# Linear attention between two expert layers: scores in 32-row tiles, running state in PSUM, and one engine masking all scores

## The chip, the cores and the metric

One core of one Trainium2 chip runs the whole program. The metric is the device time of one execution in microseconds; the times shown are the median of three runs.

## The reference, cut to what matters

`x` has 8 rows of 1024 tokens of 256 floats. Three layers follow each other:

```
x = x + 0.5 * moe(layernorm(x))
x = x + attention(layernorm(x))
x = x + 0.5 * moe(layernorm(x))
```

`moe` routes each token to its best two of 8 experts (softmax of `x @ wg`, capacity 2T/8 an expert), each expert being `gelu(d @ w_gate) @ w_down` with a hidden width of 1024. `attention` has 16 heads of 16 and no softmax:

```
q, k, v = x @ Wq.T + bq, x @ Wk.T + bk, x @ Wv.T + bv       # by head
scores = einsum(q, k) * tril(ones) * gamma[head] ** position_of_q
out = einsum(scores, v) @ Wo.T + bo
```

## The kernel before, in words

The program has three stages, each a set of five engine programs (SP, GpSimd = POOL, ScalarE = ACT, VectorE = DVE, TensorE = PE) that run their own instruction lists in order and meet at semaphores; a barrier stands between stages. Matmuls of floats are made of three reduced-precision products (`three`, L69 to L71: high x high, low x high, high x low), so each tensor is kept as a high and a low part (`split_low`, L64, makes the low one).

*Expert stages* (`moe`). After routing (one-hot matmuls, L489 to L578) a loop over 8 experts and 4 blocks of 512 slots gathers rows by GpSimd's indirect DMAs (L630), turns them (L774), multiplies up (`f_ps_up`) and down (`f_ps_out`), and scatter-adds (L667). Stage 1 gathers raw rows of x and their mean and rstd, and VectorE normalises them in place (`norm`, L731) ahead of the turn. Stage 2 gathers rows that attention has already normalised, from the table `dispatch_rows`, and skips `norm`.

*Attention* (`attention`). A loop over 8 rows, unrolled for the two blocks of 512 tokens (`b`, parity `s`) in a row, four tiles of 128 tokens (`t`) in a block. Causal attention without softmax is computed in chunks: each tile takes masked scores within its own 128 tokens, plus the product of its queries with a running state of keys times values. For a tile:
- `keys_values`: the keys turned by token (L1260) and the values go to one bank; VectorE adds biases (L1145), GpSimd copies the values into `vx`, each head's 16 columns in a slot of 32 (L998, L999).
- `scores`: for each group of 4 heads, one 128x512 product of keys by expanded queries `qd`. `qd` holds each head's 16 rows of queries in a column block of its own, zeros elsewhere; SP's queue copies them there, 8 DMAs of 32 KB a tile (L957). The four groups go to four PSUM banks (`a_ps_w`). VectorE multiplies three by the causal mask (L1152); ScalarE copies the fourth (L1040) and GpSimd masks it in SBUF (L976).
- `outputs`: the state product (L1287), 16 column tiles 32 wide, one per head (L1292), and the state product of this tile's keys and values (L1297), which VectorE masks by head and adds to `state` (L1169, L1170).
- `result`: the output projection; VectorE adds the residual (`projected`, L1187).

Once a block the next block is normalised by VectorE (L154), turned (L1240), and projected to queries (scaled by gamma's powers, L1136) and keys; the finished block is normalised by ScalarE (L1056, L1060), turned, sent to `dispatch_rows`, and multiplied by the router weights (L162, L1319).

The order of uses of the four banks is written out by hand in `USES`; `use` gives bank and turn, and each bank has a semaphore `full` and one `free`. Scores of a tile are issued well ahead of its outputs:

```python
USES = (["kv0", "s00", "s01", "s02", "s03", "kv1", "s10", "s11", "s12", "s13", "kv2", "y0", "s20", "s21", "s22", "s23",
         "kv3", "y1", "q0", "q1", "k0", "k1", "s30", "s31", "s32", "s33", "y2", "y3"])
```

Of the kernel before, what the change touches and what calls it, by code (L numbers as in the profile page):

```python
# [14 lines left out]
P = 128  # L15
# [16 lines left out]
ROW = D + 4  # L32
# [139 lines left out]
def route_first(nc, c, x, acc, w, w_gate, w_down):  # L172


    with ExitStack() as ctx:
# [13 lines left out]
        ones, wgc = sb("r_ones", [P, P]), sb("r_wgc", [P, KD, 32])  # L189
# [155 lines left out]
def moe(nc, c, w, w_gate, w_down, table, acc, tag, x=None, x_meta=None, w_next=()):  # L345
# [5 lines left out]
    with ExitStack() as ctx:  # L351
# [27 lines left out]
        with ExitStack() as rctx:  # L379
# [48 lines left out]
            def _(sp):  # L428
# [5 lines left out]
                with nc.allow_non_contiguous_dma(reason="a few words for each token"):  # L434
                    if table is None:
                        sp.dma_start(x_meta.rearrange("(t p) w -> p t w", p=P), meta[:]).then_inc(rows_sent, 16)
                    else:
                        sp.dma_start(table[BLK:, D:].rearrange("(t p) w -> p t w", p=P),
                                     meta[:, :, 0:ROW - D]).then_inc(rows_sent, 16)

                        sp.dma_start(table[0:BLK, D:].rearrange("(t p) w -> p t w", p=P),
                                     meta[:, 0:TPB, 0:ROW - D]).then_inc(rows_sent, 16)
                sp.wait_ge(rows_sent, 16 if table is None else 32)

            @block.gpsimd
            def _(pool):
# [3 lines left out]
                sub = nc.gpsimd.tensor_tensor(ex[:], lg, over_e(m[0]), ALU.subtract)  # L450
                if table is None:
                    rstd = c["rstd"][:].rearrange("p n t -> p (n t)")
                    gch.link(sub)
                    sub = nc.gpsimd.tensor_tensor(ex[:], ex[:], rstd.unsqueeze(2).to_broadcast(te), ALU.mult)
                sub.then_inc(ex_in, 1)
                pool.wait_ge(topped, 2)
                sub = nc.gpsimd.tensor_tensor(g2[:], m[1][:], m[0][:], ALU.subtract)
                if table is None:
                    gch.link(sub)
                    sub = nc.gpsimd.tensor_tensor(g2[:], g2[:], rstd, ALU.mult)  # L460
                sub.then_inc(ex_in, 1)
                if table is None:
                    nc.gpsimd.tensor_copy(meta[:, :, 4], c["mean"][:].rearrange("p n t -> p (n t)"))
                    nc.gpsimd.tensor_copy(meta[:, :, 5], rstd)
# [20 lines left out]
            def _(dve):  # L485
# [70 lines left out]
                nc.vector.tensor_scalar(slot_row[:, 0:NCOL], tab[:], -1.0 if table is not None else -1.0 - BLK, 0.0,  # L556
# [152 lines left out]
        def _(dve):  # L709
# [27 lines left out]
            if table is None:  # L737
                norm(0, GATHERS)
# [6 lines left out]
            with dve.Fori(0, E) as e:  # L745
                ch = Count(dve, chain2, per * e + start)
                for j in range(JB):
                    n = JB * e + j
                    for m in range(MF):
# [4 lines left out]
                        if m == TURN - 2 and table is None:  # L754
# [15 lines left out]
        def _(pe):  # L770
# [24 lines left out]
            if table is None:  # L795
# [620 lines left out]
```

## Time and profile before

| | us |
|---|---|
| median of 3 runs (2381.62 to 2384.83) | 2384.53 |
| profiled execution, its own time | 2381.83 |
| its span in the trace | 2380.3 |
| TensorE busy | 2168.9 (91%) |
| VectorE busy | 1457.7 (61%) |
| GpSimd busy | 1174.1 (49%) |
| ScalarE busy | 794.9 (33%) |

Expert stage 1 runs to about 903 us, attention from there to about 1541, expert stage 2 to the end. Busy shares are averages over these stages. A group's row gives its count, total and mean; a row in order of time gives start, length and, in brackets, idle time ahead of it with who ended it. TensorE's matmuls are pipelined, so their cost is the distance between starts and not the length. An fp32 matmul leaves two records, one of the three products (fp32r) one.

### The profile page before, as it was taken

The page shows a single profiled execution, that of the slowest core. Times are in us where ns is not written, and L with a number is a line of the kernel's source. Part 1 is how long each engine was busy: PE and PEld are TensorE (multiplying, and loading weights), DVE is VectorE, ACT ScalarE, POOL GpSimd, SP SyncE. Part 2 cuts the span into 40 slices and gives each one's busy share as a digit, 9 for nine tenths or more (in the row PEclk, how much of TensorE's full clock was granted, in tenths as well). Part 3 has the DMA queues.
Part 4 walks back from the last instruction along what each step waited for, and adds up shares of the span by engine and source line. Part 5 has one row for each costly group of instructions (what it writes and reads, how often), then busy time and mean ns, then how long its engine had stood idle before and what let it go on. Part 6 is the DMA issues. An engine that isn't in the chain of part 4 may idle for free. (4 is left out here: it accounts for less than half of the span.)

```text
span 2380.3 us, 42393 instructions
## 1 busy us (share of the span) xinstructions
PE 2168.9 (91%) x15551; PEld 1885.5 (79%) x15553; DVE 1457.7 (61%) x3098; ACT 794.9 (33%) x1509; POOL 1174.1 (49%) x1149
## 2 busy tenths in 40 slices
PE   5389999999999984999999999739999999999997
PEld 4278989989999973777777777528999998999986
DVE  6756566565665654676776777684545545555554
ACT  4423233232332331333333333342323323323332
POOL 5266666666666663343333433315445444444444
PEclk8789999999999996999999999879999999999998
DMA  8723332433342332232232222332423333233333
GB/s 266 119 66 60 67 79 46 83 79 47 80 80 47 80 45 62 54 81 73 61 86 53 79 74 61 91 23 72 80 47 83 61 66 78 46 80 80 45 79 44
DMA packets 154660, 172.77 MB, mean 73 GB/s; under 512 B 41056, under 2 KB 134496, under 8 KB 154464
## 3 DMA queue, kind: packets, MB, share of 16 engines
q0 software_dynamic: 61760, 97.21, 22.2%
q1 hardware_dynamic: 91888, 64.60, 10.9%
q10 hardware_dynamic: 976, 10.50, 1.4%
q8 instruction: 21, 0.34, 0.1%
q14 instruction: 15, 0.12, 0.0%
HBM read 103.73 MB, written 62.20 MB: 70 GB/s over the span
## 5 line engine op out<-in xcount | busy, mean ns | idle before, releaser
L678 ACT ACTIVATE f_gelu<-f_ps_up 128x512 f32<-128x512 f32 x514 | 307.3, 598 | 974.9 <-PE f_ps_up L71 974.9
L723 DVE CAST f_gh<-f_gelu 128x512 fp32r<-128x512 f32 x514 | 239.0, 465 | 616.9 <-ACT f_gelu L678 613.6
L69 PE MATMUL f_ps_out<-f_wdh,f_gh 128*128 128x256 f32 x2048 | 575.3, 281 | 4.5 <-DVE f_gl L64 4.4
L70 PE MATMUL f_ps_out<-f_wdh,f_gl 128*128 128x256 f32 x2048 | 572.2, 279 | 0.0
L71 PE MATMUL f_ps_out<-f_wdl,f_gh 128*128 128x256 f32 x2048 | 570.8, 279 | 0.0
L69 PE MATMUL f_ps_up<-f_xh,f_wgh 128*128 128x512 f32 x1028 | 412.9, 402 | 6.0 <-DVE f_xl L64 6.0
L69 PEld LDWEIGHTS f_ps_out<-f_wdh,f_gh 128*128 128x128 f32 x2048 | 385.9, 188 | 34.1 <-DVE f_gl L64 12.1
L71 PE MATMUL f_ps_up<-f_xl,f_wgh 128*128 128x512 f32 x1028 | 408.4, 397 | 0.0
L70 PE MATMUL f_ps_up<-f_xh,f_wgl 128*128 128x512 f32 x1028 | 408.3, 397 | 0.0
L70 PEld LDWEIGHTS f_ps_out<-f_wdh,f_gl 128*128 128x128 f32 x2048 | 384.9, 188 | 22.9
L71 PEld LDWEIGHTS f_ps_out<-f_wdl,f_gh 128*128 128x128 f32 x2048 | 385.4, 188 | 0.0
L64 DVE TENSOR_TENSOR f_gl<-f_gelu,f_gh 128x512 fp32r<-128x512 f32 x514 | 357.5, 696 | 17.7
L667 POOL DMA_INDIRECT after_moe<-f_rows,f_idx_acc x128 | 215.3, 1682 | 56.2 <-issue 29.3
L667 POOL DMA_INDIRECT out_rows<-f_rows,f_idx_acc x128 | 209.7, 1638 | 56.7 <-issue 29.3
L71 PEld LDWEIGHTS f_ps_up<-f_xl,f_wgh 128*128 128x128 f32 x1028 | 193.9, 189 | 46.5
L69 PEld LDWEIGHTS f_ps_up<-f_xh,f_wgh 128*128 128x128 f32 x1028 | 193.9, 189 | 31.1 <-DVE f_xl L64 6.8
L70 PEld LDWEIGHTS f_ps_up<-f_xh,f_wgl 128*128 128x128 f32 x1028 | 194.4, 189 | 23.6
L976 POOL TENSOR_TENSOR a_ss<-a_ss,causal 128x512 f32<-128x512 f32 x64 | 81.8, 1278 | 208.2 <-ACT a_ss L1040 208.2
L630 POOL DMA_INDIRECT f_xg<-dispatch_rows,f_idx_row x128 | 128.7, 1005 | 57.7 <-issue 29.9
L630 POOL DMA_INDIRECT f_xg<-in_x,f_idx_row x128 | 127.3, 994 | 57.0 <-issue 29.3
L630 POOL DMA_INDIRECT f_xg<-token_gates,f_idx_row x128 | 129.8, 1014 | 40.5 <-issue 40.5
L663 POOL COPY f_idx_acc<-f_slot_acc 128x4 int32 x64 | 14.2, 221 | 226.7 <-DVE f_rows L718 226.3
(238 smaller groups left out, 3496.8 us busy)
## 6 DMA issues: line engine op xcount, KB each, us to landing
f_wg_raw<-in_w_gate SPq DMA_DIRECT2D x18, 1024.0 KB, 4.9
f_wd_raw<-in_w_down SPq DMA_DIRECT2D x18, 1024.0 KB, 8.7
a_qd<-a_q SPq DMA_DIRECT2D x512, 32.0 KB, 2.0
a_xb<-after_moe POOLq DMA_DIRECT2D x18, 512.0 KB, 4.6
out_rows<-a_x POOLq DMA_DIRECT2D x17, 512.0 KB, 5.1
dispatch_rows<-a_xn POOLq DMA_DIRECT2D x17, 512.0 KB, 3.9
r_x<-in_x SPq DMA_DIRECT2D x16, 512.0 KB, 9.4
f_xg<-in_x,f_idx_row POOLq DMA_INDIRECT x128
```

What stands on the lines that cost most here:

```text
L64: return nc.vector.tensor_tensor(out, full, high.bitcast(F32), ALU.subtract)
L69: nc.tensor.matmul(out, ah, bh, start=first, stop=False)
L70: nc.tensor.matmul(out, al, bh, start=False, stop=False)
L71: return nc.tensor.matmul(out, ah, bl, start=False, stop=final)
L630: nc.gpsimd.indirect_dma_start(xg[s][:, t, cols], None, source, bass.IndirectOffsetOnAxis(ap=idx, axis=0)).then_inc(gathered[s], 16)
L663: nc.gpsimd.tensor_copy(idx_acc[:], slot_acc[:, bass.ds(n * TPB, TPB)]).then_inc(idx_set, 1)
L667: nc.gpsimd.indirect_dma_start(acc, bass.IndirectOffsetOnAxis(ap=idx_acc[:, t:t + 1], axis=0), rows[s][:, t, :], None, compute_op=ALU.add) ...
L678: nc.scalar.activation(g[s][:], ps_up[s][:], ACT.Gelu).then_inc(g_ready, 1)
L723: nc.vector.tensor_copy(gh[s][:], g[s][:]).then_inc(gh_ready, 1)
L976: nc.gpsimd.tensor_tensor(ss[t % 2][:, 12:16, :], ss[t % 2][:, 12:16, :], c["causal"][:].unsqueeze(1).to_broadcast([P, 4, CH]), ALU.mult). ...
```

## The change

Attention is rewritten. In the new one:
- Scores: head pairs. `q2` is copied to `qx` once a block, in 8 DMAs (128 KB each) where even and odd heads of a pair of 16 rows each have a column block of their own. Row group g (partitions 32g to 32g+31, two heads) gives one PSUM bank: for both halves k and the three products, four matmuls of 32 rows, 256 columns.
- VectorE masks all four banks out of PSUM, after one semaphore (`s_done`) for all.
- The work is in slots, 8 a row: slot j issues scores of tile j, then outputs of tile j-1, keys and values of tile j+1, and the result of tile j-1. Tile 64, behind the last, is computed too, on rows that aren't used.
- The running state is accumulated by TensorE in PSUM (`ps_st`) over a row; VectorE masks it by head into SBUF (one instruction where there were two).
- ScalarE normalises the incoming rows (scale and bias in one instruction) and copies keys by token; VectorE writes the values with bias straight into `vx`.
- The finished rows go unnormalised to the output and to `dispatch_rows`; their mean and rstd are kept and used as in expert stage 1: logits with centred weights `wgc`, two more multiplications on GpSimd in routing, `norm` in stage 2's loop.
- SP's queue issues all plain DMAs. The residual rows are read a second time. The block that set things up ahead of the attention block, with its barrier, goes.

In the core of the diff below, the five `slot` functions are those of SP, GpSimd, ScalarE, VectorE and TensorE, in that order; the first `scores` is VectorE's, the second TensorE's.

```diff
-ROW = D + 4
+ROW = D + MW
...
-                sub = nc.gpsimd.tensor_tensor(ex[:], lg, over_e(m[0]), ALU.subtract)
-                if table is None:
...
+                gch.link(nc.gpsimd.tensor_tensor(ex[:], lg, over_e(m[0]), ALU.subtract))
+                nc.gpsimd.tensor_tensor(ex[:], ex[:], rstd.unsqueeze(2).to_broadcast(te), ALU.mult).then_inc(ex_in, 1)
...
-            if table is None:
-                norm(0, GATHERS)
+            norm(0, GATHERS)
...
-                        if m == TURN - 2 and table is None:
+                        if m == TURN - 2:
                             norm(1 - j % 2, GATHERS * (2 * e + (j + 1) // 2 + 1))
...
+            def expand_queries(b, s):
+                sp.wait_ge(ql_ready, b + 1)
+                for h in range(HH):
+                    rows = slice(h * HD, (h + 1) * HD)
+                    sp.dma_start(qx[s][rows, :, :, h % 2, :].bitcast(F32), q2[rows].bitcast(F32)).then_inc(qx_in[s], 16)
+
+            def slot(r, j):
+                q, b, s, t = place(r, j)
+                if t == 0:
+
+                    sp.wait_ge(x2_ready, q + 1)
+                    sp.dma_start(ov[b - 1], x2[1 - s][:]).then_inc(x2_out[1 - s], 16)
+                    sp.dma_start(tv[b - 1], x2[1 - s][:]).then_inc(x2_out[1 - s], 16)
+                    load_residual(b + 1, 1 - s)
+                if t == 1:
+                    expand_queries(b + 1, 1 - s)
+                if t == 3:
+                    sp.wait_ge(xn_ready, 2 * b + 6)
+                    load_x(b + 4, s)
...
+            def slot(r, j):
+                q, b, s, t = place(r, j)
+                if t == 1:
+                    add_bias(1 - s, turns(r, j // TPB + 1))
+                if t >= 2:
+                    low_keys(b + 1, 1 - s, t - 2)
...
+            def slot(r, j, first=False):
+                q, b, s, t = place(r, j)
+                if t == 0:
+                    turned(b + 1, 1 - s)
+                if t == 3:
+                    by_expert(b - 1)
+                if not first:
+                    heads(q - 1, (j - 1) % 2)
+                keys_by_token(q + 1, (j + 1) % NV)
+                if t == 0:
+                    high_queries(b + 1, 1 - s)
+                    root(b + 2)
+                if t == 1:
+                    keys(b + 1, 1 - s, 0)
+                    normalised(b + 2, s, 0)
+                if t == 2:
+                    rows3(b - 1)
+                    keys(b + 1, 1 - s, 1)
+                if t == 3:
+                    normalised(b + 2, s, 1)
...
+            def scores(q, p):
+                dve.wait_ge(s_done, q + 1)
+                for g in range(NSUB):
+                    nc.vector.tensor_tensor(ss[p][:, g].rearrange("p k e i -> p (k e) i"),
+                                            ps_w[g][:].rearrange("p (h i) -> p h i", h=2 * KD),
+                                            c["causal"][:].unsqueeze(1).to_broadcast([P, 2 * KD, CH]),
+                                            ALU.mult).then_inc(ss_dve, 1)
...
+            def running_state(r, i):
+
+                dve.wait_ge(st_done, (NR - 1) * r + i + 1)
+                nc.vector.tensor_tensor(state[i % 2][:], ps_st[:], c["head_mask"][:].unsqueeze(1).to_broadcast([P, KD, P]),
+                                        ALU.mult).then_inc(st_ready, 1)
...
+            def slot(ch, r, j, first=False):
+                q, b, s, t = place(r, j)
+                if t == 1:
+                    roots_in(ch, b + 2)
+                if j >= 2 and not first:
+                    running_state(r, j - 2)
+                scores(q, j % 2)
+                if t == 0:
+                    turned(b + 1, 1 - s)
+                if not first:
+                    heads(q - 1, (j - 1) % 2)
+                values(q + 1, (j + 1) % NV)
+                if t == 0:
+                    queries(b + 1, 1 - s)
+                if t == 1:
+                    low_queries(b + 1, 1 - s)
+                if not first:
+                    projected(ch, r, j - 1)
+                if t == 2:
+                    statistics_in(1 - s, turns(r, j // TPB + 3))
+                if t == 3:
+                    variances_in(ch, 1 - s, turns(r, j // TPB + 3))
+                    logits_out(b - 1)
...
+            def scores(r, j, first):
+
+                q, b, s, t = place(r, j)
+                pe.wait_ge(vx_ready, q + 1)
+                pe.wait_ge(kd_ready, q + 1)
+                if not first:
+                    pe.wait_ge(x2_ready, q)
+                if t == 0:
+                    pe.wait_ge(kl_ready, 2 * b + 2)
+                    pe.wait_ge(qx_in[s], 16 * HH * turns(r, j // TPB))
+                if t == 1:
+                    pe.wait_ge(q_taken, 2 * b + 4)
+                if t >= 2:
+                    pe.wait_ge(kt_ready, 2 * b + 1 + t)
                 pos = slice(t * CH, (t + 1) * CH)
                 for k in range(KD):
+                    for n, (keys_of, part) in enumerate(((kh, 0), (kl, 0), (kh, 1))):
+                        for g in range(NSUB):
+                            rows = slice(32 * g, 32 * g + 32)
+                            last = nc.tensor.matmul(ps_w[g][:, k * 2 * CH:(k + 1) * 2 * CH], keys_of[s][rows, k, pos],
+                                                    qx[s][rows, part, k, :, pos], start=(n == 0), stop=(n == 2),
+                                                    skip_group_check=True)
+                last.then_inc(s_done, 1)
...
+            def slot(r, j, first=False):
+                q, b, s, t = place(r, j)
+                nxt = (j + 1) // TPB % 2
+                scores(r, j, first)
+                if not first:
+                    if t == 3:
+                        pe.wait_ge(lt_ready, b + 1)
+                    if t == 0:
+                        pe.wait_ge(lg_ready, b)
+                    outputs(r, j - 1)
+                pe.wait_ge(ss_dve, NSUB * q + 2)
+                if t == 3:
+                    pe.wait_ge(kt_ready, 2 * b + 4)
+                keys_by_token(nxt, (j + 1) % TPB, (j + 1) % NV)
+                values(nxt, (j + 1) % TPB)
+                if t == 0:
+                    pe.wait_ge(xtl_ready, b + 2)
                     for k in range(KD):
+                        pe.wait_ge(ss_dve, NSUB * q + 3 + k)
+                        queries(1 - s, k)
+                if t in (1, 2):
+                    pe.wait_ge(ss_dve, NSUB * q + 2 + t)
+                    keys(1 - s, t - 1)
+                if not first:
+                    result(q - 1, (j - 1) % 2)
+                    if j <= NR - 1:
+                        running_state(j - 1)
+                if t == 1:
+                    pe.wait_ge(x2_ready, TPB * b + 1)
+                    turn(x2[1 - s]).then_inc(t3_done, 1)
+                if t == 2:
+                    pe.wait_ge(xt3_ready, b + 1)
+                    logits_by_expert(nc, c["wgc"], ps_o[:, 2, :], xt3).then_inc(lt_done, 1)
+                if t == 3:
+                    nc.tensor.transpose(ps_o[:, 3, :], lt[:], c["ident"][:]).then_inc(lg_done, 1)
+                    turn_rows(b + 2)
```

## Rows read from the trace of the kernel before

**Rows 1.** The page, busy time of TensorE, share of the span, instructions.
```profile
PE 2168.9 (91%) x15551; PEld 1885.5 (79%) x15553; DVE 1457.7 (61%) x3098; ACT 794.9 (33%) x1509; POOL 1174.1 (49%) x1149
```

**Rows 2.** Windows: stretch, length, busy time by engine, granted clock, DMA share, GB/s.
```profile
700.00:800.00 100.00, 100.00 (x653) 90.32 (x652) 60.50 (x125) 32.08 (x62) 66.40 (x60) 1.00 0.38 80
1100.00:1200.00 100.00, 96.18 (x870) 78.43 (x869) 69.97 (x156) 33.93 (x63) 38.00 (x46) 1.00 0.23 60
1580.00:1600.00 20.00, 9.78 (x74) 6.36 (x72) 17.89 (x36) 9.90 (x9) 0.00 (x0) 0.99 0.24 2
2200.00:2300.00 100.00, 99.98 (x650) 90.18 (x649) 54.04 (x108) 32.64 (x64) 47.77 (x44) 1.00 0.35 65
```

**Rows 3.** TensorE in order of time, attention: start, length, line, output and inputs.
```profile
1211.34 1.03 PE L1240 MATMUL a_ps_t<-ident,a_xn 128*128 128x128 f32 x8
1212.21 0.39 PE L1287 MATMUL a_ps_o<-a_qt,a_state 128*128 128x128 f32 x2
...
1213.52 0.64 PE L1292 MATMUL a_ps_o<-a_ss,a_vx 128*32 128x128 f32 x16
1214.09 0.71 PE L1297 MATMUL a_ps_st<-a_kv 128*128 128x128 f32 x4
1214.64 0.38 PE L1260 MATMUL a_ps_w<-ident,a_kt 128*128 128x128 f32 x2
...
1215.57 0.28 PE L69 MATMUL a_ps_w<-woh,a_oth 128*128 128x256 f32 x1
...
1216.28 0.40 PE L69 MATMUL a_ps_w<-a_xth,wqh 128*128 128x512 f32 x1
...
1221.88 0.40 PE L69 MATMUL a_ps_w<-a_qd,a_kh 128*128 128x512 f32 x1
...
1224.63 0.38 PE L1287 MATMUL a_ps_o<-a_qt,a_state 128*128 128x128 f32 x2
...
1253.20 0.40 PE L69 MATMUL a_ps_w<-a_xth,wqh 128*128 128x512 f32 x1
```

**Rows 4.** Groups of weight loads in 1000 to 1500: count, busy us, mean ns.
```profile
L70 PEld LDWEIGHTS a_ps_w<-a_qd,a_kl 128*128 128x128 f32 x219 | 41.1, 188 | 7.6
L1292 PEld LDWEIGHTS a_ps_o<-a_ss,a_vx 128*32 128x32 f32 x1728 | 41.0, 109 | 13.8 <-issue 2.1 <-POOL a_vx L999 0.4
```

**Rows 5.** Groups of VectorE in 1000 to 1500: count, busy us, mean ns.
```profile
L1187 DVE TENSOR_TENSOR a_x<-a_ps_w,a_xb 128x256 f32<-128x256 f32 x54 | 22.7, 420 | 12.0 <-PE a_ps_w L71 10.8
L1136 DVE SCALAR_TENSOR_TENSOR a_qt<-a_ps_w,a_bq_c,decay 128x512 f32<-128x512 f32 x26 | 19.5, 751 | 21.1 <-PE a_ps_w L71 21.1
L64 DVE TENSOR_TENSOR a_q<-a_qt,a_q 128x1024 fp32r<-128x1024 f32 x14 | 17.2, 1225 | 32.3 <-ACT a_q L1032 32.3
```

**Rows 6.** VectorE, then GpSimd, in order of time.
```profile
1223.48 1.88 DVE L1152 TENSOR_TENSOR a_ss<-a_ps_w,causal 128x512 f32<-128x512 f32 x3
...
1227.85 1.65 DVE L1170 TENSOR_TENSOR a_state<-a_fresh,a_state 128x256 f32<-128x256 f32 x1
...
1226.83 2.38 POOL L983 TENSOR_TENSOR a_kl<-a_kt,a_kh 128x1024 fp32r<-128x1024 f32 x1
```

**Rows 7.** The last result: TensorE's first matmul, VectorE's read of it.
```profile
1528.77 0.39 PE L69 MATMUL a_ps_w<-woh,a_oth 128*128 128x256 f32 x1 [0.51 <-DVE a_otl L64]
...
1529.79 0.42 DVE L1187 TENSOR_TENSOR a_x<-a_ps_w,a_xb 128x256 f32<-128x256 f32 x1 [1.07 <-PE a_ps_w L71]
```

**Rows 8.** The first scores of attention, and its last instruction.
```profile
936.60 0.79 PE L69 MATMUL a_ps_w<-a_qd,a_kh 128*128 128x512 f32 x1 [2.62 <-DMA a_qd<-a_q]
...
1540.75 0.19 DVE L1176 COPY logits<-a_ps_t 128x32 f32<-128x32 f32 x1 [8.57 <-PE a_ps_t L1319]
```

**Rows 9.** DMAs: SP's issue time (min, median, max ns); KB, us to landing.
```profile
L957 SPq DMA_DIRECT2D a_qd<-a_q x512: 585/595/1637, 929.0 to 1507.1; - x171
...
out_rows<-a_x POOLq DMA_DIRECT2D x14, 512.0 KB, 5.1
```

**Rows 10.** The normalisation of gathered rows in expert stage 1.
```profile
L731 DVE TENSOR_SCALAR f_xg<-f_xg 128x256 f32<-128x256 f32 x120 | 42.5, 415 | 0.0
```

More of the change, by code:

```diff
@@ new lines, in _ @@
+            for b in range(2):
+                load_x(b, b)
+            with nc.allow_non_contiguous_dma(reason="two columns of biases"):
+                sp.dma_start(bq_c[:], bq.rearrange("(k p) -> p k", p=P)).then_inc(b_in, 16)
+                sp.dma_start(bk_c[:], bk.rearrange("(k p) -> p k", p=P)).then_inc(b_in, 16)
+            sp.dma_start(bv_r[:], bv.unsqueeze(0).to_broadcast([P, D])).then_inc(b_in, 16)
+            sp.dma_start(bo_r[:], bo.unsqueeze(0).to_broadcast([P, D])).then_inc(b_in, 16)
@@ new lines, in _ @@
+            act.wait_ge(b_in, 16 * 4)
+            root(0)
+            for half in range(2):
+                normalised(0, 0, half)
+            turned(0, 0)
+            root(1)
+            for half in range(2):
+                normalised(1, 1, half)
+            high_queries(0, 0)
+            for k in range(KD):
+                keys(0, 0, k)
+            keys_by_token(0, 0)
+            slot(-1, NR, first=True)
+            with act.Fori(0, B) as r:
+                for j in range(1, NR + 1):
+                    slot(r, j)
@@ new lines, in _ @@
+            ch = Count(dve, chain)
+            for b in range(2):
+                statistics_in(b, 1)
+                variances_in(ch, b, 1)
+                if b == 0:
+                    roots_in(ch, 0)
+            turned(0, 0)
+            roots_in(ch, 1)
+            dve.wait_ge(b_in, 16 * 4)
+            queries(0, 0)
+            low_queries(0, 0)
+            statistics_in(0, 2)
+            variances_in(ch, 0, 2)
+            dve.wait_ge(zeroed, 1)
+            values(0, 0)
+            slot(ch, -1, NR, first=True)
@@ L1248, in project, with queries, keys @@
                                  xth[s][:, j, :], xtl[s][:, j, :], j == 0, j == KD - 1)
[L1249 to L1257 removed]
+                return last
+            def queries(s, k):
+                project("q", k, s, 2 + k).then_inc(q_done, 1)
+            def keys(s, k):
+                project("k", k, s, 2 + k).then_inc(k_done, 1)
@@ new lines, in result, with running_state @@
+            def result(q, p):
+                pe.wait_ge(otl_ready, q + 1)
+                pe.wait_ge(kd_ready, q + 3)
+                for k in range(KD):
+                    last = three(nc, ps_w[1][:, 0:D], oth[p][:, k, :], otl[p][:, k, :],
+                                 w_hi["o"][:, k, :], w_lo["o"][:, k, :], k == 0, k == KD - 1)
+                last.then_inc(y_done, 1)
+            def running_state(i):
+                v = i % NV
+                for k in range(KD):
+                    last = nc.tensor.matmul(ps_st[:, k, :], kd[v][:, k * P:(k + 1) * P], vx[v][:, 4 * k:4 * k + 4, 0:4:3, :],
+                                            start=(i == 0 and k == 0), stop=(i == NR - 2 and k == KD - 1),
+                                            skip_group_check=True)
+                last.then_inc(st_done, 1)
@@ new lines, in _ @@
+            turn_rows(0)
+            pe.wait_ge(xtl_ready, 1)
+            for k in range(KD):
+                queries(0, k)
+            for k in range(KD):
+                pe.wait_ge(q_taken, k + 1)
+                keys(0, k)
+            turn_rows(1)
+            pe.wait_ge(kt_ready, 2)
+            keys_by_token(0, 0, 0)
+            values(0, 0)
+            slot(-1, NR, first=True)
+            with pe.Fori(0, B) as r:
+                for j in range(1, NR + 1):
+                    slot(r, j)
```

617 lines of the change are left out of this document (213 added, 404 removed).

## The prediction, written before the changed kernel ran

> **What bounds the kernel now.** I read the page first, then three stages by windows, then the attention loop in order of time on TensorE and VectorE, then its groups by line. The page gives TensorE 91% of the span [rows 1]. The windows show that this is not an average that hides something: both expert stages hold it at 100% and attention at 95 to 97% [rows 2], with the rest of each engine under it. So a change in attention is worth what it takes from the period of a block of 512 tokens there. That period is 36.9 us in the block shown (1216.28 to 1253.20) [rows 3].
>
> The timeline prices TensorE's pieces, each from the start of one row to the start of the next [rows 3]: turning a block 0.87, the outputs of one 128-token tile 1.88, its state product 0.55, its keys by token and values 0.93, its result 0.71, four projections 5.60 (1.40 each), its scores 2.75. A block has four tiles: scores 11.0, outputs 7.5, keys and values 3.7, results 2.8, projections 5.6, state 1.9 (seven of eight tiles), two turns 1.7, router logits 0.7. Together 34.9; about 2 us are waits.
>
> **The change, part by part.** *Scores.* Twelve matmuls of 128 rows and 512 columns become 24 of 32 rows and 256 columns. In total the columns are the same, so everything hangs on whether the four row groups run at once. The trace before has no row tile. Its bounds: one after another, 24 at half of a 512-column start-to-start (2.75/12 = 0.229 us) is 24 x 0.115 = 2.75 us, no gain; four at once is 6 x 0.115 = 0.7. The nearest row is the column tile of the outputs: eight fp32 matmuls recorded as 16 take 0.57 us (1213.52 to 1214.09), 0.036 us a record, where two whole fp32 ones of the same columns take 0.55 [rows 3]. That is four at once. 24 at 0.036 is 0.86; I take S = 0.9 us a tile, and keep 0.7 and 2.75 as ends.
>
> The Trainium skill (TensorE: Matmul & The Clock Gate, Part 3: Packing small matmuls) says that matmuls of different row groups run together, weight loads included, and gives 3.07 times for four of them; by it S would be 2.75 / 3.07 = 0.9, and no run before shows it. The same page (Part 2, LDWEIGHTS) says that a load costs by its columns whatever its rows; the two load rows agree with that slope [rows 4]. It speaks against the change; by it, if loads queue, S would be about 2.6: rival B.
>
> *VectorE.* It masked three banks and now four, at 0.60 us each back to back: three in 1.88 us, of which 0.08 is latency that the next instruction hides [rows 6]. It loses half of the keys-and-values add (512 to 256 columns), the second state add, and the input normalisation (four instructions, to ScalarE). ScalarE loses its score copy and the output normalisation; GpSimd loses its mask and the copies into vx. By durations VectorE has per block: 16 masks 9.7; heads, values, x2, state and statistics, 23.5 instructions of 256 columns at 0.42, 9.9; two low parts 1024 wide at 1.22, 2.4; two query scalings at 0.75, 1.5 [rows 5]; some dozen small ones 2: 25.5 us, below 37. TensorE has 34.9 - 11.0 + 4 x 0.9 = 27.5. Neither total is the period, since the new order hands each tile back and forth.
>
> *The chain of a tile.* Scores of tile q wait for x2 of tile q-2 and free banks; VectorE's heads stand behind all four masks; the result stands behind the heads; x2 stands behind the result; the next scores wait for x2. Counting from the end of the scores: masks 4 x 0.60 + 0.12 = 2.52; heads 0.42 - 0.08 = 0.34, to 2.86, the result from 2.95; its last matmul is read by VectorE 1.02 us after its first starts (1528.77 to 1529.79) [rows 7], so x2 from 3.97 to 4.39; then S and 0.16 of pipeline. A bare tile: 4.6 + S = 5.5 us. TensorE's outputs and keys and values (1.88 + 0.93 = 2.8) just fit beside the masks, its state product beside x2. The four slots of a block add to it:
> - slot 0: the 1024-wide low part of x stands between masks and heads (1.22 - 0.08 = 1.14), then two query projections (2.8) hold the result to 6.5; the query scalings, x2 to 7.8. Slot 8.0 + S.
> - slot 1: VectorE enters late by 0.75 us (statistics 0.6, two small root instructions behind ScalarE, state mask 0.4), and the outputs wait for that state mask. Then TensorE has 0.75 + 1.88 + 0.93 + 1.40 + 0.71 + 0.55 + 0.87 = 7.1. Slot 7.3 + S. The low part of the queries has two SBUF inputs, and such an instruction waited for GpSimd before: 1.65 us instead of 0.42, ending just after GpSimd's 2.38 us one [rows 6]. The residual add lands about there; I add 0.45 (bounds 0 and 1.65).
> - slot 2: 1.88 + 0.93 + 1.40 + 0.71 + 0.55 + 0.6 for logits = 6.1. Slot 6.25 + S.
> - slot 3: TensorE 5.56 + S, but VectorE needs 7.5 (masks 2.5, three of 256 and a statistic 1.7, input statistics, aggregates and logits 2.7, state mask 0.4). Slot 7.5.
>
> Sum 8.0 + 7.3 + 0.45 + 6.25 + 7.5 + 3 x 0.9 = 32.2 us a block. For 16 blocks that is 515 us from the end of the first scores to that of tile 64's.
>
> *Around the loop.* The first scores start at 936.60, behind the expanded queries [rows 8]. The separate block with its barrier goes, but the first expansion still issues eight DMAs at 0.595 us [rows 9], now of 128 KB; I take 934.5 (930 to 940). After the last scores of the extra tile 64: x2 at 7.8, then two stores of 512 KB at 5.1 us [rows 9], beside the last logits: 13.5. End: 934.5 + 1.1 + 515 + 13.5 = 1464. The same point before is 1540.9 [rows 8]. Gain 77 us.
>
> *Expert stage 2.* Gathered rows are now normalised on VectorE, 4 x 0.415 us a block, exactly as stage 1 does [rows 10]. Stage 1 holds TensorE at 100% with it, VectorE at 61 of 100 [rows 2], so inside the loop it costs nothing; uncovered it would be 32 x 1.7 = 53 us. Once, ahead of the first turn, nothing covers it: 1.6 us. GpSimd's two multiplications by rstd and two copies in routing lie beside VectorE's one-hot work; the metadata DMA loses its second part: nothing. Bounds for both, 0 and 4 us.
>
> *Queues.* SP's queue now carries everything: stores wait for x2, the eight query DMAs for the low part in slot 1, x loads for the normalised rows in slot 3. Behind the eight (4.8 us of issue) stands only a load for two blocks on; the queries are needed some 15 us later. Cost nothing; uncovered, 7 us in a block.
>
> Sum against the profiled execution: 2380.3 - 77 + 1.6 = 2305 of span, 2306.5 with its 1.5 outside. The median shown is 2.7 above that execution: **2309 us**.
>
> **Rivals.**
>
> *B, row tiles do not overlap.* Each of the 24 matmuls brings a load of 128 columns. Loads last 0.188 us for 128 columns and 0.109 for 32 [rows 4], 0.82 ns a column, so 24 of 0.105 one after another are 2.5 us. The column tile cannot exclude it: its 16 loads of 32 columns are 0.42 us, within its 0.57. With S = 2.75 the slots are 10.75 + 10.5 + 9.0 + 8.3 = 38.6: 6.4 more a block, 102 in all, 2411 us, **slower** than before. Above S = 1.9 slot 3 too is TensorE's, and from S = 2.4 on the block is at 37.0 and the whole gain gone. For it: every instruction has a load of its own. Against it: different row groups read different partitions. The Trainium skill's rule on load time (same page, Part 2, LDWEIGHTS) stands behind this rival.
> *C, partial overlap.* A round of four costs load plus stream, 6 x 0.22 = 1.3 us: 3 x 0.4 x 16 = 20 us more, 2329.
> *D, VectorE meets GpSimd.* The low queries wait for residual add and low keys, and small instructions of slot 3 too: 1.2 and 0.8 us a block, 32 us, 2341. For it: the 1.65 us instruction.
> *E, the chain is shorter than walked,* the slots bound by VectorE's busy time, 29 us a block with gaps: 51 us less, 2258.
> *F, the clock falls,* since TensorE now pauses in each tile. Against it: the stretch 1580 to 1600 has it busy 9.8 of 20 us at 0.99 of the 2.4 GHz [rows 2]. At the lower level, 1.2 GHz, TensorE's 27.5 us a block would be 55: 23 more, 2677.
> *G, the row order does nothing to the time,* VectorE eating just what TensorE saves, 36.8 us a block: 2383.
>
> **How the numbers follow.** Chances: forecast 0.50, C 0.13, D 0.14, E 0.09, B 0.08, F 0.02, G 0.04. B, half of F and half of G lie above the time before. 0.2% (5 us) is what a measurement of this kernel can tell. Faster 0.86, same 0.03, slower 0.11. The range holds forecast, C, D and most of the way to E: 2268 to 2352.
>
> **What would show it.** Right: score matmuls of 32 rows starting 0.03 to 0.04 us apart, a block period near 32, TensorE idle most behind VectorE's x2 or masks, the clock at 1.00, stage 2 still at 100%. Wrong: starts 0.11 apart (B), a low-query instruction over 2 us (D), a period under 30 (E), TensorE idle behind expanded queries or x loads.

## The result, and the profile after

| | us |
|---|---|
| before, median of 4 runs (2381.62 to 2384.83) | 2383.66 |
| changed, median of 4 runs (2306.38 to 2307.24) | 2306.85 |
| ratio, 95% interval | 0.9679, 0.9662 to 0.9695 |
| span of the changed kernel (forecast 2305) | 2305.5 |

The changed kernel is faster by 3.2%. On a second chip it took 2306.84 against 2382.99. The forecast was 2309.

The page first: busy times by engine, and the granted clock in 40 slices of the span.

```profile
PE 2064.0 (90%) x16381; PEld 1798.4 (78%) x16381; DVE 1472.7 (64%) x3183; ACT 763.4 (33%) x1452; POOL 1036.5 (45%) x928
...
PEclk8789999999999997899999999789999999999998
```

TensorE lost 104.9 us of busy time against [rows 1], yet the span is only 74.8 shorter. The rest became idle time, and the windows say where (stretch, length, busy time by engine, clock, DMA share, GB/s):

```profile
700.00:800.00 100.00, 100.00 (x653) 90.31 (x652) 61.27 (x126) 33.09 (x66) 65.36 (x59) 1.00 0.36 75
1200.00:1300.00 100.00, 89.31 (x1135) 72.62 (x1133) 76.38 (x179) 33.59 (x65) 14.68 (x9) 1.00 0.41 98
2100.00:2200.00 100.00, 99.98 (x655) 90.38 (x654) 60.98 (x128) 34.66 (x69) 46.70 (x42) 1.00 0.34 67
```

The expert stages are as full as in [rows 2]. In attention TensorE went from 96% to 89% and VectorE from 70% to 76%, GpSimd from 38% to 15%, and the clock stayed at 1.00 although TensorE now pauses in each tile. The next view is TensorE in order of time, its scores and what it waited for (in brackets), answering [rows 3] and, in its first row, [rows 8]:

```profile
940.23 0.59 PE L1239 MATMUL a_ps_w<-a_qx,a_kh 32*128 32x256 f32 x4 [8.02 <-DMA a_qx<-a_q]
...
1203.15 0.39 PE L1239 MATMUL a_ps_w<-a_qx,a_kh 32*128 32x256 f32 x4 [0.61 <-DVE a_x L1126]
...
1210.80 0.39 PE L1239 MATMUL a_ps_w<-a_qx,a_kh 32*128 32x256 f32 x4
1211.02 0.29 PE L1239 MATMUL a_ps_w<-a_qx,a_kl 32*128 32x256 f32 x4
1211.13 0.41 PE L1239 MATMUL a_ps_w<-a_qx,a_kh 32*128 32x256 f32 x8
1211.37 0.29 PE L1239 MATMUL a_ps_w<-a_qx,a_kl 32*128 32x256 f32 x4
1211.49 0.29 PE L1239 MATMUL a_ps_w<-a_qx,a_kh 32*128 32x256 f32 x4
1211.71 0.49 PE L1252 MATMUL a_ps_o<-a_qt,a_state 128*128 128x128 f32 x2
...
1217.90 0.39 PE L1239 MATMUL a_ps_w<-a_qx,a_kh 32*128 32x256 f32 x4
...
1224.67 0.39 PE L1239 MATMUL a_ps_w<-a_qx,a_kh 32*128 32x256 f32 x4
...
1226.48 0.49 PE L1252 MATMUL a_ps_o<-a_qt,a_state 128*128 128x128 f32 x2 [0.82 <-DVE a_state L1112]
...
1234.54 0.39 PE L1239 MATMUL a_ps_w<-a_qx,a_kh 32*128 32x256 f32 x4 [0.26 <-DVE a_x L1126]
...
1242.84 0.39 PE L1239 MATMUL a_ps_w<-a_qx,a_kh 32*128 32x256 f32 x4
...
1446.74 0.39 PE L1239 MATMUL a_ps_w<-a_qx,a_kh 32*128 32x256 f32 x4
```

A tile's 24 score matmuls take 1211.71 - 1210.80 = 0.91 us up to the next instruction, S as forecast. That is 0.038 each on average, but they start in rounds of four: 1210.80, 1211.02, then a round every 0.12 us. From 940.23 to 1446.74 there are 16 blocks in 506.5 us, 31.66 each, where the forecast had 32.2. From scores to scores the block shown gives slot 2 7.10, slot 3 6.77, slot 0 9.87, slot 1 8.30. In the first block of a row slot 1 takes 7.65, as there is no state to wait for (1203.15 to 1210.80). Where TensorE waits, 1000 to 1400 (us, times, longest):

```profile
PE a_ps_o L1252 <- DVE a_state L1112: 20.2, 31, 0.8
PE a_ps_w L1263 <- DVE a_ss L1104: 8.1, 7, 1.2
PE a_ps_w L69 <- DVE a_xtl L64: 6.0, 13, 0.5
PE a_ps_w L1239 <- DVE a_x L1126: 5.8, 13, 0.6
```

All four are waits for VectorE, so the chain of a tile sets the period, as the prediction had it. But the largest wait is for the masked running state, where the prediction named x2 or the masks of the scores as what TensorE would wait for most.

### The profile page after: what moved, and what is told of

Its sections match the earlier page's. It is cut to its first block and busy times, and to the rows that moved or that the text cites. A ratio compares the mean times of both kernels' runs of the same rounds, so it can differ in the third digit from the quotient of the medians.

```text
span 2305.5 us, 43333 instructions
## 1 busy us (share of the span) xinstructions
PE 2064.0 (90%) x16381; PEld 1798.4 (78%) x16381; DVE 1472.7 (64%) x3183; ACT 763.4 (33%) x1452; POOL 1036.5 (45%) x928
## 5 line engine op out<-in xcount | busy, mean ns | idle before, releaser
L69 PEld LDWEIGHTS f_ps_out<-f_wdh,f_gh 128*128 128x128 f32 x2048 | 385.8, 188 | 34.5 <-DVE f_gl L64 12.6
L69 PEld LDWEIGHTS f_ps_up<-f_xh,f_wgh 128*128 128x128 f32 x1028 | 193.9, 189 | 30.7 <-DVE f_xl L64 6.5
L940 POOL TENSOR_TENSOR a_xr<-a_xr,a_bo_r 128x1024 f32<-128x1024 f32 x17 | 40.3, 2371 | 339.4 <-DMA a_xr<-after_moe 339.4
L1104 DVE TENSOR_TENSOR a_ss<-a_ps_w,causal 128x512 f32<-128x512 f32 x260 | 161.1, 682 | 17.9 <-PE a_ps_w L1239 17.9
```

What stands on the lines that cost most here:

```text
L69: nc.tensor.matmul(out, ah, bh, start=first, stop=False)
L940: nc.gpsimd.tensor_tensor(xr[s][:], xr[s][:], bo_r[:].unsqueeze(1).to_broadcast([P, TPB, D]), ALU.add).then_inc(xr_ready, 1)
L1104: nc.vector.tensor_tensor(ss[p][:, g].rearrange("p k e i -> p (k e) i"), ps_w[g][:].rearrange("p (h i) -> p h i", h=2 * KD), c["causal"][: ...
```

## The experiments

*The price of the scores, and what makes them cheap.* The first run issues the scores twice; the second changes the order of the row groups; the third keeps 24 matmuls of 256 columns but gives each all 128 rows.

```diff
-                    for n, (keys_of, part) in enumerate(((kh, 0), (kl, 0), (kh, 1))):
+                    for m, (keys_of, part) in enumerate(2 * ((kh, 0), (kl, 0), (kh, 1))):
+                        n = m % 3
```

> The changed kernel with each tile's 24 score matmuls issued twice (the second set starts the sums anew, so the values are the same), S from 0.9 to 1.8 us. My theory, the hand-to-hand chain: three of four slots hold S on their path and slot 3 has cover from VectorE's backlog, so 3 x 0.9 x 16 = 43 us more, 2350. Rival, TensorE sets all four slots: 4 x 0.9 x 16 = 58 more, 2365. Rival, VectorE paces the loop and S is hidden: under 10 us more.

Measured 2355.0 (2354.91 to 2356.09), ratio to before 0.9877 (0.9859 to 0.9894): 48 us over the changed kernel, between the theory's 43 and the rival's 58. But slot by slot it bears out neither. The second set adds 0.72 us to a tile's scores. In the second block of a row slot 2 grew by all of that (7.10 to 7.82), slot 3 by 0.25 (6.78 to 7.03), slot 0 by 0.1 (9.87 to 9.97) and slot 1 not at all (8.29). Of the 48 us, 30 lie in slots 0 and 1 of the blocks with which a row begins. There, in seven of the eight rows, TensorE stood in or ahead of its scores with nothing in the profile to wait for ("issue"), which it never did in the changed kernel's attention; and the page's row of the queue that brings instructions rose from 22 packets (0.36 MB) to 89:

```profile
PE a_ps_w L1240 <- issue: 16.3, 9, 3.2
...
q8 instruction: 89, 1.46, 0.3%
```

So the loop's longer code was most likely loaded anew for each row; that is argued from these two rows, not shown. The total is therefore no price of S. The slots are: a longer S counts in full in one slot of four, where the forecast's sum had it in three. In slots 0 and 1 VectorE comes late to the masks, and S has room there: in slot 0 of the changed kernel the first mask starts 1.67 us behind the start of the scores, which take 0.91.

```diff
-                    for n, (keys_of, part) in enumerate(((kh, 0), (kl, 0), (kh, 1))):
-                        for g in range(NSUB):
+                    for g in range(NSUB):
+                        for n, (keys_of, part) in enumerate(((kh, 0), (kl, 0), (kh, 1))):
```

> The same 24 matmuls in another order: all three products of one 32-row group, then the next group. My theory, that row groups overlap with each other and a group not with itself, starts in order: per half 9 rounds of 0.115 instead of 3, S = 2.1 us, so (3 x 1.2 + 0.4) x 16 = 64 us more, about 2370, with starts alternating between close and 0.115 apart. Rival, small matmuls are cheap in any order: S stays 0.9 and the time 2307. Rival, the order breaks all overlap: S = 2.75 and 2410.

Measured 2307.92 (2306.23 to 2309.22), ratio 0.9681 (0.9664 to 0.9698): nothing. The starts of a tile show why:

```profile
1210.19 0.41 PE L1239 MATMUL a_ps_w<-a_qx,a_kh 32*128 32x256 f32 x4
1210.41 0.30 PE L1239 MATMUL a_ps_w<-a_qx,a_kl 32*128 32x256 f32 x4
```

In the program the first group comes first, with a product of the keys' high part (kh), one of their low part (kl) and another of kh. In the trace four kh start within 0.03 us and four kl follow 0.22 later, the same rounds as in the changed kernel. So the first matmul of each later group starts ahead of the second one of the first group. The theory that neighbours in the queue must differ in row group fell. It left two explanations open, overlap or matmuls that are short by themselves, which the runs on one group and on six in a row tell apart.

```diff
-                            rows = slice(32 * g, 32 * g + 32)
+                            rows = slice(0, P)
```

> The changed kernel with the 24 score matmuls on all 128 rows and 256 columns each (sums over all four groups: the scores are not those of the heads). It prices the rewrite without row tiles, rival B of the prediction. My theory: starts 0.115 apart, S = 2.75, (3 x 1.85 + 1.05) x 16 = 106 us more, 2413, slower than the kernel before. Rival, the rewrite's gain lies mostly in its order and engines: no more than 40 us are lost and it stays faster than before.

Measured 2406.8 (2405.23 to 2408.56), ratio 1.0094 (1.0076 to 1.0113): 0.9% slower than before, and the interval does not hold 1. S is 2.96 us here, the mean block 37.70:

```profile
1205.31 0.72 PE L1239 MATMUL a_ps_w<-a_qx,a_kh 128*128 128x256 f32 x4
...
1208.27 0.39 PE L1252 MATMUL a_ps_o<-a_qt,a_state 128*128 128x128 f32 x2
```

So the rewrite without overlapping row tiles loses 24 us, and with them it gains 77: the S of rival B, forecast at 2411. The total came close while the slots did not: S grew by 2.05, slot 2 by 1.94, slots 0 and 3 by 1.5 each, slot 1 by 0.9 (second block of a row).

*Overlap, or a short matmul?* Every score matmul on rows 0 to 31; then the right rows, but six of one group in a row:

```diff
-                            rows = slice(32 * g, 32 * g + 32)
+                            rows = slice(0, 32)
```

> All 24 score matmuls of a tile read rows 0 to 31 (one row group), in the changed kernel's order; their number, columns, banks and loads are unchanged. Left out: the scores of the heads in the other 96 rows. It settles why the order of the row groups did nothing. Theory O (overlap between different row groups is what makes them cheap, and TensorE looks far enough ahead to find it in either order): with one group only nothing can overlap, S goes from 0.9 to the 2.96 that the 128-row form took, a block to 37.7, the time to about 2407. Rival M (a 32-row, 256-column matmul is short by itself, whichever rows it is on): S stays at 0.9, the time at 2307. Between: the loads overlap but the streams do not, S 1.8, 2355, as with the scores issued twice.

Measured 2477.66 (2475.35 to 2485.11), ratio 1.0404 (1.0382 to 1.0425). The scores of one tile:

```profile
1204.04 0.74 PE L1239 MATMUL a_ps_w<-a_qx,a_kh 32*128 32x256 f32 x4
...
1207.11 0.49 PE L1252 MATMUL a_ps_o<-a_qt,a_state 128*128 128x128 f32 x2
```

Windows of the same kernel: an earlier tile's scores, what came behind them, and a long stretch.

```profile
1182.20:1185.20 3.00, 3.00 (x25) 2.88 (x24) 0.54 (x2) 0.37 (x1) 0.73 (x1) 1.00 0.77 127
1185.20:1188.50 3.30, 3.30 (x37) 2.06 (x36) 2.48 (x4) 0.00 (x0) 0.00 (x0) 0.53 1.01 165
1300.00:1400.00 100.00, 98.04 (x868) 83.30 (x858) 58.89 (x130) 27.25 (x53) 13.83 (x8) 0.87 0.35 79
```

In the first of these views S is 3.07 us: a 32-row matmul takes as long as a 128-row one, and the gain is overlap alone, so rival M (short by itself) fell. The Trainium skill (TensorE: Matmul & The Clock Gate, "Why this matters for your kernels") says that a matmul of 32 rows takes the time of one of 128 and only concurrent tiles gain; the two trace readings, 2.96 and 3.07 for 24, agree. Most of the 71 us beyond the 2407 expected are the clock. Behind the scores of some tiles, 3 us of matmuls that all read rows 0 to 31, TensorE was granted 0.53, near the lower of its two levels (1.2 of 2.4 GHz), though it was busy all the while; over 1300 to 1400 the mean is 0.87. The slots in which the clock stayed at 1.00 add up to 38.3 us a block, near the 37.7 with 128 rows; the mean block took 42.4. The same stretch with 128 rows in each score matmul:

```profile
1300.00:1400.00 100.00, 96.36 (x998) 84.56 (x997) 64.48 (x152) 29.97 (x59) 14.96 (x9) 1.00 0.35 79
```

```diff
-                for k in range(KD):
-                    for n, (keys_of, part) in enumerate(((kh, 0), (kl, 0), (kh, 1))):
-                        for g in range(NSUB):
+                for g in range(NSUB):
+                    for k in range(KD):
+                        for n, (keys_of, part) in enumerate(((kh, 0), (kl, 0), (kh, 1))):
```

> The same 24 matmuls on their own row groups, but all six of one group in a row, then the next group (the earlier order had three in a row and cost nothing). Theory O (overlap found by looking ahead): the look has an end; if it ends before six, S grows toward 4 x 6 x 0.115 = 2.75 and the time toward 2400; if not, 2307. Rival M (short by itself): 2307 whatever the order. Read together with the run on one group: there O and M differ by 100 us.

Measured 2347.26 (2341.79 to 2349.47), ratio 0.9855 (0.9839 to 0.9872): 40 us lost to order alone.

```profile
1203.71 0.38 PE L1239 MATMUL a_ps_w<-a_qx,a_kh 32*128 32x256 f32 x1
1203.94 0.28 PE L1239 MATMUL a_ps_w<-a_qx,a_kl 32*128 32x256 f32 x1
1204.05 0.39 PE L1239 MATMUL a_ps_w<-a_qx,a_kh 32*128 32x256 f32 x3
1204.28 0.28 PE L1239 MATMUL a_ps_w<-a_qx,a_kl 32*128 32x256 f32 x2
1204.40 0.40 PE L1239 MATMUL a_ps_w<-a_qx,a_kh 32*128 32x256 f32 x4
...
1205.65 0.49 PE L1252 MATMUL a_ps_o<-a_qt,a_state 128*128 128x128 f32 x2
```

S is 1.94 us. The counts of neighbouring rows show it building up: one matmul alone twice, then two or three at once and never four, 15 rounds where the changed kernel has 6. If each row group held three matmuls ahead of the shared queue, the next group would start three rounds of 0.117 us later, and S would grow over 0.91 by 3 x 3 x 0.117 = 1.05, to 1.96; with three in a row nothing would be lost. That fits both orders (nine rounds more), but the depth of three is inferred from two runs, not shown.

*Stage 2's normalisation,* left out (stage 2 then works on raw rows):

```diff
-            norm(0, GATHERS)
+            if table is None:
+                norm(0, GATHERS)
...
-                        if m == TURN - 2:
+                        if m == TURN - 2 and table is None:
```

> The changed kernel without the normalisation of gathered rows in expert stage 2 (left out; the gathered rows go raw to the turn). My theory: inside the loop it is hidden, at the start it costs what its four instructions took there, 3.2 us in the trace, so 2303 to 2304. Rival, it also costs in the loop, VectorE being fuller: 2290 or less.

Measured 2305.59 (2304.76 to 2305.96), ratio 0.9669 (0.9652 to 0.9686), 1.3 us under the changed kernel: in 32 blocks the loop pays nothing. The trace gives the price at the start better than the time does: from its first VectorE instruction to the end, stage 2 takes 838.7 us here against 841.4 with the normalisation, but this execution came to stage 2 1.03 us later than the changed kernel's. From the first gather to the first turn it is 1530.25 - 1523.51 = 6.7 us, against 10.1 with it (and 6.8 before, 1600.30 to 1607.12). The changed kernel's four instructions, beside GpSimd, answer [rows 10]:

```profile
1529.29 3.19 DVE L720 TENSOR_SCALAR f_xg<-f_xg 128x256 f32<-128x256 f32 x4 [7.46 <-DMA f_xg<-dispatch_rows,f_slot_row]
1529.36 0.71 POOL L376 TENSOR_TENSOR f_wdl<-f_wd_raw,f_wdh 128x256 fp32r<-128x256 f32 x1
...
1532.53 0.69 PE L762 MATMUL f_ps_in<-ident,f_xg 128*128 128x128 f32 x2 [13.99 <-DVE f_xg L720]
```

GpSimd's subtractions fill these 3.2 us; in the later blocks of stage 2, with none beside them, the four take 1.4 to 1.5 us from start to end. The trace of before had both cases already: 2.96 us beside the same subtractions in the first block of stage 1 (119.95), and 1.38 in the second.

*VectorE's share of the chain.* The state mask, which heads the list of waits, moves from the head of the next slot to right behind `x2`:

```diff
                 nc.vector.tensor_tensor(x2[s][:, t, :], ps_w[1][:, 0:D], xr[s][:, t, :], ALU.add).then_inc(x2_ready, 1)
+                if state_of is not None:
+                    running_state(r, state_of)
...
-                if j >= 2 and not first:
-                    running_state(r, j - 2)
                 scores(q, j % 2)
```

> The state mask moved on VectorE from the head of a slot to right behind x2 of the slot before, ahead of the statistics. TensorE's outputs wait for it in the trace three times a block: 0.82, 0.82 and 0.38 us. My theory: in slot 1 the wait is on TensorE's path (0.82 a block), in slots 0 and 3 the next wait (low part of x, heads) takes it up: 13 us less, 2294. Rival, all of it counts: 2.0 x 16 = 32 us less, 2275. Rival, none, the statistics behind it are as late as it was: 2307.

Measured 2295.47 (2294.62 to 2296.22), ratio 0.963 (0.9617 to 0.9643): 11.4 us less. Slot 1 went from 8.29 to 7.46, but only in the second block of a row, and slot 3 from 6.78 to 6.48 in every block: 8 x 0.83 + 16 x 0.30 = 11.4. The 13 expected had slot 1 in all 16 blocks and nothing in slot 3, so its closeness is partly luck. Slot 0 stayed near 9.84, where a new wait took the old one's place:

```profile
PE a_ps_o L1253 <- DVE logits L1141: 12.6, 13, 1.0
```

Next, the subject of the title: VectorE masks three banks, ScalarE copies the fourth and GpSimd masks it in SBUF.

```diff
+        ND = NSUB - 1
...
-                for g in range(NSUB):
+                for g in range(ND):
...
+                nc.scalar.copy(ss[p][:, NSUB - 1].rearrange("p k e i -> p (k e) i"),
+                               ps_w[NSUB - 1][:].rearrange("p (h i) -> p h i", h=2 * KD)).then_inc(ss_act, 1)
...
+                nc.gpsimd.tensor_tensor(last, last, c["causal"][:].unsqueeze(1).to_broadcast([P, 2 * KD, CH]),
+                                        ALU.mult).then_inc(masked, 1)
```

> VectorE masks three banks; ScalarE copies the fourth and GpSimd masks it in SBUF, as in the kernel before. My theory: VectorE's chain is 0.6 us shorter in each slot, but only slot 0 (behind slot 3's backlog) has it on the path: about 1.06 a block, 17 us less, 2290. Rival, VectorE's masks set every slot: 4 x 0.6 x 16 = 38 less, 2268. Rival, ScalarE's heads and GpSimd's late mask take it back: 2307 or more.

Measured 2297.97 (2296.81 to 2298.43), ratio 0.964 (0.9626 to 0.9653): 8.9 less, about half of what was expected. Only slot 0 shrank (9.87 to 9.27), and slot 1 of a row's second block grew (8.29 to 8.40). The group of VectorE's heads, 1000 to 1400, tells where the rest went, first in the changed kernel:

```profile
L64 DVE TENSOR_TENSOR a_otl<-a_ps_o,a_oth 128x256 fp32r<-128x256 f32 x51 | 21.5, 421 | 3.6 <-ACT a_oth L1002 3.6
```

and then with the fourth mask handed over:

```profile
L64 DVE TENSOR_TENSOR a_otl<-a_ps_o,a_oth 128x256 fp32r<-128x256 f32 x51 | 21.5, 421 | 21.0 <-ACT a_oth L1013 21.0
```

VectorE's idle time ahead of the heads grew by 17.4 us in 51 tiles, 0.34 of the 0.60 us saved in each: it now waits for the outputs and ScalarE's copy of them. Masking the fourth bank on VectorE rather than sharing it cost 9 us, no more.

> Early state mask and shared masks together. My theory: the waits are different ones, so the gains add: 30 us less, 2277. Rival, they take the same wait: no better than the better of the two.

Measured 2284.31 (2283.88 to 2286.75), ratio 0.9584 (0.9571 to 0.9597): 22.5 less, a little over the 20.2 of the two apart: the gains add. They fall short of the 30 us expected because each was smaller than its own forecast (11.4 of 13, 8.9 of 17). The same wait for the logits remains (15.1 us in 14 times, 1000 to 1400). VectorE's statistics of incoming rows stand ahead of them in slot 3, while in slot 0 it idles 0.98 us ahead of the query scalings. So:

```diff
                 values(q + 1, (j + 1) % NV)
+                if t == 0 and not first:
+                    variances_in(ch, s, turns(r, (j - 1) // TPB + 3))
...
                 if t == 3:
-                    variances_in(ch, 1 - s, turns(r, j // TPB + 3))
                     logits_out(b - 1)
```

> The version with the early state mask and three banks on VectorE (2284.3), and with the input rows' second statistics, aggregates and the small addition (0.75 + 0.38 + 0.17 us on VectorE) moved from slot 3 to slot 0, behind the values and ahead of the query scalings, where VectorE stood idle 0.98 us. Theory: slot 0's masks start late because of these instructions (TensorE waits 1.1 us a block there), so about 1.0 to 1.2 us a block comes off slots 3 and 0: 16 to 19 us, 2266 to 2268. Rival 1: the logits, which come from TensorE late in slot 3, are the true wait; then under 5 us. Rival 2: the moved work delays the query scalings by 0.4 us in slot 0, the longest slot: 6 us given back, about 2273.

Measured 2272.36 (2271.56 to 2272.72), ratio 0.9537 (0.9521 to 0.9553): 12.0 less, under the 16 to 19 expected. The block fell from 30.38 to 29.62, all of it in slot 0 (9.40 to 8.65), and the wait for the logits is gone from the list:

```profile
PE a_ps_w L1283 <- DVE a_ss L1121: 8.1, 7, 1.2
PE a_ps_w L1258 <- DVE a_x L1144: 6.1, 14, 0.6
```

The number is rival 2's, its cause is not: the first query scaling came 6.04 us behind the start of the scores, 0.58 earlier than before (6.62), right behind the moved work. The masks limit the gain. They start 1.04 us behind the start of the scores where it was 1.64, and now wait for the scores themselves:

```profile
1088.79 0.40 PE L1258 MATMUL a_ps_w<-a_qx,a_kh 32*128 32x256 f32 x4
...
1089.83 1.89 DVE L1121 TENSOR_TENSOR a_ss<-a_ps_w,causal 128x512 f32<-128x512 f32 x3 [0.67 <-PE a_ps_w L1258]
```

*Ahead of the loop.* A four-element instruction of VectorE took 2.57 us in the changed kernel, beside a fill of GpSimd's:

```profile
909.93 3.52 POOL L962 MEMSET a_qx<- 128x4096 f32 x1
...
910.90 2.57 DVE L1068 TENSOR_SCALAR a_sd<-a_mv 128x4 f32<-128x4 f32 x1
```

```diff
-            nc.gpsimd.memset(qx[1][:].bitcast(F32), 0.0).then_inc(zeroed, 1)
             pool.wait_ge(b_in, 16 * 4)
...
                 low_keys(0, 0, k)
+            nc.gpsimd.memset(qx[1][:].bitcast(F32), 0.0).then_inc(zeroed, 1)
             masked_scores(0, 0)
```

> The last version (2272.4), with GpSimd's fill of the second expanded-query buffer (3.52 us) moved behind its low keys of block 0, ahead of its first mask. Ahead of the loop a VectorE instruction of 4 elements a row took 2.41 us there (2.57 in the changed kernel) instead of the 0.17 that it takes later, while this fill ran. Theory (GpSimd's fill holds the small SBUF instruction): it takes 0.17, everything up to the first scores comes 2.2 to 2.4 us earlier (937.9 instead of 940.2, when stage 1 ends at the same point) and the time is about 2270. Rival: GpSimd's residual add (2.34 us), which moves up into the fill's place, holds the same or the next small instructions, and the gain is under 1 us. The total is near the limit of what can be told, so the durations in the trace decide.

Measured 2269.95 (2269.25 to 2270.13), ratio 0.9519 (0.9506 to 0.9532), the time that the theory gave, but not for its reason: that is luck. The instruction fell to 0.17, and another small one took the hold beside the residual add, as the rival had it:

```profile
909.25 0.17 DVE L1085 TENSOR_SCALAR a_sd<-a_mv 128x4 f32<-128x4 f32 x1
...
911.21 2.33 POOL L942 TENSOR_TENSOR a_xr<-a_xr,a_bo_r 128x1024 f32<-128x1024 f32 x1 [2.97 <-DMA a_xr<-after_moe]
911.25 2.32 DVE L1094 SCALAR_TENSOR_TENSOR a_nm<-a_mv,a_rs 128x4 f32<-128x4 f32 x1
```

From the first statistics to the first scores it is 30.3 us (907.29 to 937.6) against 30.7 (909.45 to 940.16) in the version before: 0.4 us gained. The other 2 us came ahead of attention, in code that both versions share (the same fill starts at 901.97 instead of 904.08). The two profiled executions of the changed kernel itself differ there as well, 903.73 and 902.42, and the intervals of the two versions' ratios overlap. So this last step is not told apart from none. Its time is the lowest that was run, 1.6% under the changed kernel, but only the step to 2272 is explained.

## Why the prediction was right, and where it was not

- **The scores, S = 0.9.** Measured 0.91; the forecast had it from a row of column tiles [rows 3]. The doubt about loads (rival B) was fair: a load of 32 rows lasts as long as one of 128, mean 183 against 188 ns in [rows 4], but loads of different groups overlap too. The run on one group shows S without that.
- **The chain of a tile and the block, 32.2.** Measured 31.66, so the term of 515 us was 506.5, 8.5 too much. By slot: slot 2 forecast 7.15, measured 7.10; slot 1 8.65, measured 8.29 in the second block of a row and 7.65 in the first, which has no state to wait for; slot 0 8.9, measured 9.87; slot 3 7.5 (its terms add up to 7.3), measured 6.78. The last two err against each other: VectorE's backlog of slot 3 (statistics, aggregates, logits) was priced in slot 3, but the scores of slot 0 go ahead of it, and it holds slot 0's masks; together 16.4 forecast, 16.65 measured. That S stands in the sum three times did no harm at S = 0.9, but what a longer S adds it has wrong: the scores issued twice show it in full in slot 2 alone. Moving that backlog into slot 0's idle time took 12 us off. The mask block was walked right: four in 2.48 us against 2.52.
- **The 0.45 us for VectorE meeting GpSimd in slot 1** was not there. The low queries (1208.01 to 1209.23) were done before GpSimd's residual add began at 1210.04, since the residual rows land 5.8 us after their issue. Without it slot 1 would have been 8.20, near the 8.29 of a row's second block. By itself it is 16 x 0.45 = 7 us; the first block's missing wait, 8 x 0.64 = 5 us, and the shortfall of slots 0 and 3 make up the rest of the 8.5 with opposite signs.
- **The first scores, 934.5,** came at 940.23, just outside the 930 to 940 given (938.49 in the profiled execution on the second chip). The trace shows two things that the forecast did not name: a small VectorE instruction held 2.4 us by GpSimd's fill, and the landing of the eight larger DMAs, 4.3 us behind 5.61 of issue. Their shares of the 5.7 us are not shown; moving the fill gained 0.4 us, since the residual add then held the next instruction.
- **The tail and the sum.** From the last scores at 1446.74 to stage 2's first instruction of VectorE at 1464.14 it took some 2 us more than forecast. That instruction came at 1541.87 before, so the gain is 77.7 us against 77 forecast. This closeness is luck: -8.5 in the loop, +5.7 ahead of it and +2 behind it nearly cancel. The span came out within 1 us (2305.5 for 2305); the 2309 was 2 us too long because the 2.7 us added to the profiled execution did not come again (2307.24 profiled, 2306.85 the median).
- **Expert stage 2, +1.6,** was +2.9 (841.4 against 838.4 us from its first VectorE instruction to the end), inside the bounds of 0 and 4. The mis-sized term is the first block's normalisation, 3.2 us beside GpSimd's subtractions and not 1.7; without it stage 2 takes 838.7. In the loop nothing, as forecast.
- **The rivals.** B did not happen. Its S, built by hand with 128 rows, took 2406.8 where 2411 was worked out; with 32-row matmuls that cannot overlap it took 2477.66, as the clock fell too. C (partial overlap) did not happen, but the six-in-a-row order shows what it looks like, 2347. D named an interference that the traces do show, at the wrong place. E's slack existed: 34.5 us came out by reordering VectorE and sharing one mask (2272), at 29.6 us a block where E had 29. F stayed away here, and came in the run on one row group.

## What to carry to other kernels

Small matmuls on four different row groups took less than a third of the time that they take one after another (0.91 against 3.07 us for 24), and only while several groups could start side by side. Read their starts in the trace, and keep runs on one group short: three in a row cost nothing here, six did, and nothing between was measured. When a chain hands each tile back and forth between two engines, walk it slot by slot and ask, of each instruction ahead of the one that is waited for, whether a later slot has idle time for it. And read the place of a gain in the trace even when the total comes out as expected: of the 48 us that the doubled scores cost, 30 lay at the row starts and were not what the run was made to measure.

## What the runs showed of the hardware that was not expected

- The order of row groups does not matter with three of a group in a row (S 0.93), where matmuls of later groups start ahead of earlier ones of the first group, and costs 1 us in 24 matmuls with six (S 1.94).
- Matmuls that read one row group alone brought the granted clock down to 0.53 for the stretch behind them though TensorE was busy in all of both stretches (mean 0.87 over 100 us); with all four groups or 128 rows it was 1.00.
- Small VectorE instructions on SBUF were held until GpSimd's instruction beside them ended: 2.57 us beside a fill, where the same one takes 0.17 alone, and another 2.32 beside an add of 2.33. Four normalising instructions took 3.2 us beside GpSimd's subtractions and 1.4 to 1.5 without. The Trainium skill (SBUF — State Buffer, "Who interferes with whom") calls the port pair that the two share an exclusive lock, not a split of bandwidth; the 2.32 beside 2.33 agrees.
- With 24 more matmuls a tile in TensorE's loop, TensorE stood 16.3 us in nine waits at the starts of rows with nothing to wait for, and the queue of instructions carried 89 packets instead of 22.
